# The first output stage in another order: x turned before the next projection, the inversion a batch later

### Which function is being tuned?

```python
# x: (4, 512, 128); attn: (4, 8 heads, 512, 64)
rms = jnp.sqrt(jnp.mean(attn * attn, axis=-1, keepdims=True))
attn = gamma * (attn / (rms + EPS)) * (1.0 - LAMBDA_INIT)
attn = attn.transpose(0, 2, 1, 3).reshape(B, T, 2 * H * D)
x = _layernorm(x + attn @ Wout)
...
input_acts = gelu(jnp.einsum('bsd,nd->bsn', x, input_patterns))   # 1024 patterns
input_acts_seq = input_acts.mean(axis=1)
top_input_acts, top_input_idx = jax.lax.top_k(input_acts_seq, k_input)
...
```

### What was edited?

On TensorE, x of batch b is turned before the projection of batch b + 1 from batch 1 on; `project` is called head by head, and the projection of batch 3 stands between the patterns of batch 2. `finish` is split into `begin` (add, statistics) and the rest, with a semaphore `y_taken` after the add, which `turn_y` now waits for in place of `x1`. `begin(1)` stands ahead of `low(0)`. `invert_last` moves from batch 0 to batch 1, with `cut_rest` and `stack_parts` behind it. ScalarE's copies of y and of the factor parts move between Gelus. Fourteen matmuls whose result is not used stand at the head of TensorE's program. `spread_factors(1)` and the matmuls for `ms` change places with parts of `project(0)`.

```diff
@@ vector
-            for b in range(B):
-                finish(b)
-                if 1 <= b and b + 1 < B:
-                    norm(b + 1)
-                if b == 1:
-                    cut_rest(1)
-                low(b)
-                if b == 0:
-                    invert_last()
-                if b == 1:
-                    stack_parts(1)
+            begin(0)
+            finish(0)
+            begin(1)
+            low(0)
+            finish(1)
+            norm(2)
+            low(1)
+            invert_last()
+            cut_rest(1)
+            begin(2)
+            finish(2)
+            stack_parts(1)
+            norm(3, 0, 2)
+            low(2)
+            norm(3, 2)
+            begin(3)
+            finish(3)
+            low(3)
...
+            def begin(b):
+                x = M.x[:, TPB * b:TPB * (b + 1), :]
                 dve.wait_ge(y, b + 1)
-                link(nc.vector.tensor_tensor(x, x, PS[:, 5, :].rearrange("p (t d) -> p t d", d=D), ALU.add))
+                nc.vector.tensor_tensor(x, x, PS[:, 5, :].rearrange("p (t d) -> p t d", d=D), ALU.add).then_inc(y_taken, 1)
+                dve.wait_ge(y_taken, b + 1)
                 for t in range(TPB):
                     ins = nc.vector.bn_stats(M.stats[:, t, :], M.x[:, TPB * b + t, :])
                 link(ins)
                 for t in range(TPB):
                     ins = nc.vector.bn_aggr(M.mv[:, t, :], M.stats[:, t, :])
                 link(ins)
+
+            def finish(b):
...
@@ scalar
             take_yT(0)
+            take_yT(1)
             for b in range(B):
-                if b + 1 < B:
-                    take_yT(b + 1)
                 act.wait_ge(x1T, b + 1)
                 nc.scalar.activation(M.x16[:, 0, b * S:(b + 1) * S], PS[:, 7, :], ACT.Copy).then_inc(x_hi, 1)
-                if b == 1:
-                    middle(1)
                 for n in range(NTI):
+                    if b == 1 and n == 3:
+                        take_yT(2)
+                    if b == 1 and n == 5:
+                        high(1)
+                    if b == 1 and n == 7:
+                        middle(1)
+                    if b == 2 and n == 5:
+                        take_yT(3)
...
-                if b == 0:
-                    high(1)
@@ tensor
+            for _ in range(14):
+                pe.matmul(PS[:, 7, :], M.pat16[:, 0, 0:P], M.pat16[:, 1, 0:S], start=True, stop=True)
             pe.wait_ge(stacked, 1)
             spread_factors(0)
...
-            project(0)
-            spread_factors(1, 0, 2)
-            turn_y(0)
-            for b in range(B):
-                if b + 1 < B:
-                    spread_factors(b + 1, 2)
-                    project(b + 1)
...
-                if b + 1 < B:
-                    turn_y(b + 1)
...
+            project(0, 0)
+            project(0, 1)
+            spread_factors(1, 0, 1)
+            project(0, 2)
+            spread_factors(1, 1, 2)
+            project(0, 3)
...
+            turn_y(0)
+            spread_factors(1, 2)
+            for h in range(HP):
+                project(1, h)
+            spread_factors(2, 0, 2)
+            turn_y(1)
+            turn_x(0)
+            for n in range(NTI):
+                pattern(0, n)
+            spread_factors(2, 2)
+            turn_x(1)
+            for h in range(HP):
+                project(2, h)
+            for n in range(NTI):
+                pattern(1, n)
+                if n == 3:
+                    turn_y(2)
+            pe.wait_ge(stacked, 2)
+            spread_factors(3, 0, 2)
+            turn_x(2)
+            for n in range(NTI):
+                pattern(2, n)
+                if n == 0:
+                    spread_factors(3, 2)
+                if n in (1, 2, 3, 4):
+                    project(3, n - 1)
+                if n == 6:
+                    turn_y(3)
+            turn_x(3)
+            for n in range(NTI):
+                pattern(3, n)
             pe.wait_ge(M.ffn_in, 16 * M.n_ffn)
```

More of the change, by code:

```diff
@@ L831, in l0_output @@
         rest = sem("rest")
+        y_taken = sem("y_taken")
         stacked = sem("stacked")
@@ L871, in invert_last, with norm @@
                 dve.wait_ge(inv, 1)
-            def norm(b):
-                for h in range(HP):
+            def norm(b, first=0, last=HP):
+                for h in range(first, last):
                     o = M.o[:, h, b * S:(b + 1) * S]
@@ L878, in norm @@
                     nc.vector.tensor_tensor(o, o, PS[:, 2 + h % 2, :], ALU.mult).then_inc(normed, 1)
-            def finish(b):
+            def begin(b):
                 x = M.x[:, TPB * b:TPB * (b + 1), :]
                 dve.wait_ge(y, b + 1)
-                link(nc.vector.tensor_tensor(x, x, PS[:, 5, :].rearrange("p (t d) -> p t d", d=D), ALU.add))
+                nc.vector.tensor_tensor(x, x, PS[:, 5, :].rearrange("p (t d) -> p t d", d=D), ALU.add).then_inc(y_taken, 1)
+                dve.wait_ge(y_taken, b + 1)
                 for t in range(TPB):
@@ L974, in spread_factors, with project @@
                     pe.matmul(PS[:, 2 + h % 2, :], M.spread[:, b, h, :], M.invs[b // 3], start=True, stop=True).then_inc(spr, 1)
-            def project(b):
-                if b >= 1:
+            def project(b, h):
+                if h == 0 and b >= 1:
                     pe.wait_ge(yT_c, b)
[L981 to L985, removed]
+                pe.wait_ge(normed, HP * b + h + 1)
+                mm = pe.matmul(PS[:, 6, :], M.Wout[:, h, :], M.o[:, h, b * S:(b + 1) * S],
+                               start=(h == 0), stop=(h == HP - 1))
+                if h == HP - 1:
+                    mm.then_inc(yT, 1)
             def turn_y(b):
@@ L989, in turn_y @@
                 if b >= 1:
-                    pe.wait_ge(x1, b)
+                    pe.wait_ge(y_taken, b)
                 for t in range(TPB):
@@ L994, in turn_y, with turn_x @@
                 mm.then_inc(y, 1)
[L996 to L1003, removed]
-            project(0)
-            spread_factors(1, 0, 2)
-            turn_y(0)
-            for b in range(B):
-                if b + 1 < B:
-                    spread_factors(b + 1, 2)
-                    project(b + 1)
+            def turn_x(b):
                 pe.wait_ge(x1, b + 1)
@@ L1017, in _, with pattern @@
                 mm.then_inc(x1T, 1)
-                if b + 1 < B:
-                    turn_y(b + 1)
[L1021 to L1037, removed]
+            def pattern(b, n):
+                i = b * NTI + n
+                xh, xl = (M.x16[:, k, b * S:(b + 1) * S] for k in range(2))
+                ph, pl = (M.pat16[:, k, n * P:(n + 1) * P] for k in range(2))
+                if i >= 2:
+                    pe.wait_ge(gelu, i - 1)
+                if n == 0:
+                    pe.wait_ge(x_hi, b + 1)
+                pe.matmul(PS[:, i % 2, :], ph, xh, start=True, stop=False)
+                pe.matmul(PS[:, i % 2, :], pl, xh, start=False, stop=False)
+                if n == 0:
+                    pe.wait_ge(x_lo, b + 1)
+                pe.matmul(PS[:, i % 2, :], ph, xl, start=False, stop=True).then_inc(acts, 1)
@@ new lines, in _ @@
+            for _ in range(14):
+                pe.matmul(PS[:, 7, :], M.pat16[:, 0, 0:P], M.pat16[:, 1, 0:S], start=True, stop=True)
+            pe.wait_ge(stacked, 1)
+            spread_factors(0)
+            project(0, 0)
[4 more added lines that the diff above has]
+            project(0, 3)
+            pe.wait_ge(sq, 1)
+            for h in range(HP):
+                mm = pe.matmul(PS[32 * h:32 * h + 32, 4, :], M.blk[:, 32 * (B - 1):32 * B], M.sqb[B - 1][:, h, :],
+                               start=True, stop=True, skip_group_check=True)
@@ new lines, in _ @@
+            mm.then_inc(ms, 1)
+            turn_y(0)
[9 more added lines that the diff above has]
+            turn_x(1)
+            for h in range(HP):
+                project(2, h)
[3 more added lines that the diff above has]
+                    turn_y(2)
```

### What did one profiled run look like?

One profiled execution on the slowest core, in us unless ns is written; L12 is line 12 of the kernel. 1 busy time (PEld: TensorE's weight loads), 2 busy tenths in 40 slices (PEclk: granted clock), 3 DMA queues, 4 the chain that ended last, 5 costly groups with the idle time before them and its releaser, 6 DMA issues. The chain is left out here.

```text
span 900.2 us, 14754 instructions
## 1 busy us (share of the span) xinstructions
PE 739.3 (82%) x5016; PEld 347.8 (39%) x5016; DVE 759.6 (84%) x1489; ACT 669.1 (74%) x1420; POOL 178.6 (20%) x206
## 2 busy tenths in 40 slices
PE   6689889989987677632378999999969999999995
PEld 2333333343333233212233111111236667666664
DVE  5999999999999866477757999999348899899986
ACT  3899999998899533623055888898838888878784
POOL 0000000000000000000009627000004555555463
PEclk9899999989899899955579999999979999999998
DMA  4111121111140230260001000100000000000000
GB/s 157 47 59 36 36 71 36 36 58 49 35 144 1 73 80 0 72 211 0 1 20 51 2 7 30 36 2 2 1 0 2 2 2 14 2 2 12 2 13 13
DMA packets 34091, 31.93 MB, mean 35 GB/s; under 512 B 4896, under 2 KB 29728, under 8 KB 34016
## 3 DMA queue, kind: packets, MB, share of 16 engines
q1 hardware_dynamic: 33872, 30.85, 10.6%
q10 hardware_dynamic: 144, 0.13, 0.0%
HBM read 14.13 MB, written 1.05 MB: 17 GB/s over the span
## 5 line engine op out<-in xcount | busy, mean ns | idle before, releaser
L783 DVE TENSOR_REDUCE neg_max<-PS 128x2 f32<-128x1024 f32 x128 | 149.8, 1220 | 13.4 <-PE PS L630 12.0
L373 DVE TENSOR_REDUCE neg_max<-PS 128x2 f32<-128x1024 f32 x128 | 155.8, 1218 | 4.6 <-PE PS L231 4.2
L1653 POOL CAST exp_ring<-exp_ring 128x512 f16<-128x512 f32 x144 | 115.6, 804 | 198.1 <-ACT exp_ring L1632 197.9
L738 ACT ACTIVATE exp_ring<-PS 128x512 f32<-128x512 f32 x256 | 137.4, 601 | 17.7 <-PE PS L662 17.3
L1791 DVE TENSOR_TENSOR exp_ring<-exp_ring 128x512 f16<-128x512 f32 x144 | 105.0, 746 | 13.6 <-POOL exp_ring L1653 5.2
L1562 PE MATMUL PS<-w_high,exp_ring 128*128 128x128 f16 x576 | 103.9, 219 | 12.2 <-DVE exp_ring L1791 11.3
L1627 ACT ACTIVATE exp_ring<-PS 128x512 f32<-128x512 f32 x144 | 85.8, 596 | 33.1 <-PE PS L1550 28.6
L240 PE MATMUL PS<-ident,exp_ring 128*128 128x128 f32 x512 | 85.1, 291 | 26.2 <-ACT turned L315 25.4
L1565 PE MATMUL PS<-w_high,exp_ring 128*128 128x128 f16 x576 | 103.7, 219 | 0.0
L1564 PE MATMUL PS<-w_low,exp_ring 128*128 128x128 f16 x576 | 103.7, 219 | 0.0
L240 PEld LDWEIGHTS PS<-ident,exp_ring 128*128 128x128 f32 x512 | 57.5, 145 | 109.6 <-issue 68.9
(11 more groups left out here) (283 smaller groups left out, 1329.3 us busy)
## 6 DMA issues: line engine op xcount, KB each, us to landing
q_stack<-qk_parts SPq DMA_DIRECT2D x57, 128.0 KB, 2.4
k_stack<-qk_parts SPq DMA_DIRECT2D x57, 128.0 KB, 2.3
qk_parts<-in_piwT SPq DMA_DIRECT2D x1, 2048.0 KB, 9.1
w_stage<-in_fcT SPq DMA_DIRECT2D x8, 256.0 KB, 4.2
w_stage<-in_prT SPq DMA_DIRECT2D x8, 256.0 KB, 3.3
x_transposed<-in_xT SPq DMA_DIRECT2D x4, 256.0 KB, 4.9
V<-in_patT SPq DMA_DIRECT2D x1, 512.0 KB, 5.2
spread<-in_spread SPq DMA_DIRECT2D x1, 512.0 KB, 5.8
```

The source lines that it names most:

```text
L373: nc.vector.tensor_reduce(M.nm0[:, n % 4, :], PS[:, bank:bank + 2, :], AX.X, ALU.max, negate=True)\
L738: nc.scalar.activation(M.Pr[:, n % RING, :], PS[:, 4 + n % 3, :], ACT.Exp, scale=A.scale).then_inc(exp_done, 1)
L783: nc.vector.tensor_reduce(cols, PS[:, bank:bank + 2, :], AX.X, ALU.max, negate=True).then_inc(freed, 1)
L1653: nc.gpsimd.tensor_copy(M.hh[n % A.Q], M.sq[n % A.SB]).then_inc(hi_done, 1)
```

### What were the times without the change?

| | |
|---|---|
| median of 3 runs | 906.39 us (905.71 to 920.15) |
| the profiled execution's own time | 902.0 us |
| its span in the profile | 900.2 us |
| busy: TensorE, VectorE, ScalarE | 739.3, 759.6, 669.1 us |
| first copy of the stage starts on ScalarE | 308.98 us |

### What happened to the run time?

New time over old: 1.0096, so slower.

The changed kernel takes 916.9 us (median of 7 runs) beside 908.08 us of the kernel before (7 runs): ratio 1.0096, 95% interval 1.0067 to 1.0125. It is slower by about 1%, and 915.0 us were predicted. In some executions TensorE ran at a granted clock of 0.50 in the second attention, more than 100 us behind the stage, and the whole took over 20 us longer; so what the stage itself takes is compared by its length in the traces.

What follows compares the result with a forecast made beforehand. Each batch was taken as bound by its chain from projection to first Gelu, the last Gelu setting the end. A later end of +7.0 us and 1.5 us for idle stretches on TensorE gave 915.0 us, between 906 and 921.

Steps and rivals of the forecast that it cites:

- the first Gelu starts 1.3 us later: Batch 0: `begin(1)`, estimated at 2.0 us, now ahead of `low(0)`, with the later turn moves the first Gelu to 332.6.
- first Gelu at 343.3 in place of 349.12: Batch 1: x turned ahead of projection, and a 3.6 us projection replacing one of 5.05, bring the first Gelu sooner.
- the stack at 356.7: Batch 2: VectorE finishes the stack at 356.7, TensorE waits for it before turning x, first Gelu near 359.7.
- bare for 10 us: Batch 3: projection between patterns ends near 366; copy through high and low then stand uncovered for 10 us, until 376.5.
- +7.0 us of order: End of the stage: after batch 3's late chain, eight Gelus of 0.8 us end at 382.9 instead of 376.0.
- +1.5 us of clock: TensorE: two idle stretches of 5 us cost an estimated 1.5 us more.
- The other side: 906 us if batch 3's stack is ready when batch 1's patterns end, 5.3 us sooner, and both clock losses stay away.

### Why was the prediction right, and where it was not?

The forecast was 915.0 us in a range of 906 to 921, and 916.9 was measured. Counted from the 906.39 us then known for the kernel before it was 8.6 us more; 8.8 more were measured. The direction, the gain in batch 1 and the two losses behind it came as foreseen; the sum was close by luck, because two errors cancelled.

**The main cause.** The projection of batch 3 stands between the patterns of batch 2. So it ends late, and most of what batch 3 needs behind it (finish, turn x, split) runs when ScalarE has no Gelu left: the last Gelu of batch 2 starts at 373.1 and the first of batch 3 at 381.2. From the first Gelu of batch 2 to the first of batch 3 the time grew from 7.83 to 18.61 us. With only this projection put back ahead of the patterns, that stretch fell to 8.59 us and the stage from 75.09 to 66.43 us (66.25 before the change); done alone in the kernel before, the same placement made the stage 6.5 us longer. The second cause is the inversion of the last factors a batch later: with it alone put back into batch 0, TensorE's wait of 5.4 us ahead of x of batch 2 became 2.1 and the stage took 69.9 us. With both put back it took 63.5, so what is left of the change, above all x turned ahead of the projection, shortens the stage.

**How much is order and how much is clock.** With both parts put back the stage ran at full clock by itself; with unused matmuls in TensorE's idle stretches it did so in the other cases, and then each step can be read at full clock. With both parts put back the stage took 63.53 us, 2.7 less than before; with only the projection put back 64.76, so the later inversion costs 1.2; with neither 68.88, so the projection between the patterns costs 4.1. The stage of the changed kernel itself, without the unused matmuls, took 75.09: the dips take 6.2 us more. 1.8 of these lie ahead of batch 1, where neither of the two parts made the idle stretches longer; the other 4.4 lie behind the two idle stretches of 5.38 and 4.78 us that the two parts opened. Of the 8.66 us that the projection put back gave, 1.8 are the dip ahead of batch 1 and 4.1 the order, so 2.7 are clock (an estimate by difference): with its clock this placement costs some 6.9 us of the stage's 8.8.

**Batch 0: "the first Gelu starts 1.3 us later".** This step failed. It came 0.28 us sooner from the start of the stage (22.05 in place of 22.33 us). The forecast counted on a later turn; in fact VectorE's finish of batch 0 began 1.0 us sooner, 13.37 in place of 14.35 us from the start. TensorE ran the first part at a granted clock of 1.00 (310 to 320 us) where it had 0.66 before, and the matmuls for `ms` took 1.06 in place of 1.94 us. The forecast has no term for the fourteen unused matmuls at the head. All six kernels with them ran this part at 1.00, with 1.7 us of idle time ahead of them; the two without them ran it at 0.66 and 0.70, behind idle stretches of 4.7 and 5.1 us. The 2.0 us that the add and the statistics of batch 1 cost ahead of `low(0)` were right (330.85 to 332.85 us).

**Batch 1: first Gelu at 343.3 in place of 349.12, 5.8 us gained.** The size was right: 6.1 us, counted from the start of the stage. So was it that x is turned ahead of a projection of 3.60 us at full clock. The reading of the rest was not. The forecast let a projection of 5.05 us leave the gap behind batch 0 and another of 3.60 take its place. The projection of 5.05 us is that of batch 2, and it stands in this gap in both kernels. What left the gap is TensorE's idle time of 3.89 us and the slow clock behind it, and part of the gain (2.6 us at full clock) is owed to the inversion, which no longer holds up batch 1 on VectorE; the forecast names it only as a cost of batch 2.

**Batch 2: the stack at 356.7, and 2.2 us of the gain left.** The outcome was right: from the start of the stage 2.6 us are left, and TensorE waited 5.38 us where the forecast had 5.3. Two small errors cancel in it: the stack was done 1.5 us sooner from the start of the stage than forecast, and from there to the first Gelu it took 4.2 in place of 3.0 us, at a lowered clock.

**Batch 3: bare for 10 us, first Gelu 6.7 us later than before.** Right in mechanism, somewhat short: 8.2 us later, from the start of the stage. From the end of the projection to the first Gelu pass 10.5 us, and TensorE's idle stretch of 4.78 us is one of the two of 5 us that were forecast. From the first Gelu of batch 2 the forecast had 16.8 us, and 18.61 were measured; at full clock it took 16.09, so what was too short is the clock.

**The two sizes that cancelled.** The forecast had +7.0 us of order and +1.5 us of clock. With unused matmuls in the three idle stretches the clock stayed at 1.00 and the stage took 68.88 us: the order alone is worth +2.6, and the dips took 6.2 us with them. So the term of the sum that was mis-sized is the clock (1.5 in place of 6.2), hidden by an order term that was too large (1.8 us too much in batch 0, 1.3 ahead of batch 2, 0.7 ahead of batch 3, the rest elsewhere). The forecast's own rows priced the clock higher: one such stretch, of 3.89 us, made the projection behind it 1.45 us longer (5.05 in place of 3.60), so two come to 2.9. Measured behind the two were 4.4 us, and 1.8 lie ahead of batch 1, where the forecast had no dip at all: Gelus of batch 0 there started 1.28 us apart in place of 0.8.

**The other side.** The forecast named the stack being ready, together with a full clock, as the way back to 906. With the inversion put back, so that the stack was ready, the kernel took 910.0 us, with dips left in batches 0 and 3; putting back the projection, which the forecast did not name there, gave 906.5. Both conditions at once were not run. By the full-clock lengths above the stage would then take 63.53 + 4.12, some 67.7 us, an estimate: still 1.4 more than before.

### What carries over to other kernels?

An order that fills gaps in one engine's queue is judged by the chain that starts behind the moved piece: here four heads of projection fitted between the patterns, and of the 10.5 us that follow the fourth more than 7 came out from under the Gelus. Follow the last batch to its end, since no later batch covers what it leaves bare. An idle stretch of TensorE is to be priced with the slow work behind it; unused matmuls in the gaps are a cheap way to see how much of a loss is clock and how much is order. They are a way to measure here, and not shown to be a remedy: with them the stage was 6.2 us shorter, yet three of four whole runs took over 934 us.

### What did the runs show of the hardware that was not expected?

The clock's dip in batch 0 comes in some traces and not in others, with the same instructions of TensorE up to there. In the changed kernel TensorE was idle for 1.63 us ahead of x and 0.69 us ahead of the first pattern, and then worked at the lower level, 1.2 GHz, one matmul each 0.43 us; the kernel with the projection of batch 3 put back was idle for 1.64 and 0.69 us, and worked at 2.4 GHz, one each 0.22 us. The changed kernel, in its timeline:

```profile
332.34 0.61 PE L1024 MATMUL PS<-turned,pat_halves 128*128 128x512 f16 x1 [0.69 <-ACT turned L963]
...
334.46 0.63 PE L1025 MATMUL PS<-turned,pat_halves 128*128 128x512 f16 x1
334.89 0.63 PE L1028 MATMUL PS<-turned,pat_halves 128*128 128x512 f16 x1
```

And the kernel with the projection put back:

```profile
332.05 0.39 PE L1024 MATMUL PS<-turned,pat_halves 128*128 128x512 f16 x1 [0.69 <-ACT turned L963]
...
333.79 0.38 PE L1025 MATMUL PS<-turned,pat_halves 128*128 128x512 f16 x1
334.00 0.38 PE L1028 MATMUL PS<-turned,pat_halves 128*128 128x512 f16 x1
```

The Trainium skill, page "TensorE: Matmul & The Clock Gate", Part 1, says of the slow matmuls at the start of a kernel that their number is "run-variable" for one and the same kernel. The dip here lies in the middle of the kernel and the two traces, with six microseconds at the lower level in one and none in the other, are of two kernels, so no run here shows that.

The kernel with the inversion put back dips there as the changed kernel does, and the one with both parts put back does not. Whether the execution or something else in these kernels decides is open, with one trace of each.

Longer idle stretches show no such difference between the traces. Behind each of 3.9 to 5.4 us in the stage (nine, in five kernels) TensorE worked at the lower level for a while; behind those of 2.1 and 2.8 us (two kernels each) it kept the higher one. Where unused matmuls filled the two long stretches of the changed kernel, the granted clock was 1.00 behind them.

And a busy TensorE is no safeguard: in two executions it ran from 500 to 550 us at a granted clock of 0.50 while it was busy for 47.8 of 50 us. The matmuls of L677, 605 ns each in the changed kernel, took 1061 ns there.
